# Block transfers cut to the diagonal blocks, and the convolution of v on GpSimd

**Profiler page.** How to read it: one execution, slowest core, us unless ns; L and a number is a source line. 1 busy time by engine, 2 the same in 40 slices (tenths; PEclk the granted TensorE clock), 3 DMA queues, 4 the chain that set the end, 5 groups by cost and what they waited for, 6 DMA issues and landing times. The chain is left out here.

```text
span 1609.7 us, 31643 instructions
## 1 busy us (share of the span) xinstructions
PE 1320.4 (82%) x12724; PEld 953.7 (59%) x12724; DVE 935.3 (58%) x2193; ACT 509.8 (32%) x1137; POOL 481.6 (30%) x413
## 2 busy tenths in 40 slices
PE   2888876965778988989889889898898899885685
PEld 1555554633466666766666667666666676675352
DVE  2878872233567576575675766856757667533222
ACT  0444441214324333243242342433323424222130
POOL 2000003041432433533534335334343353211304
PEclk9899997987889999999999999999999999895797
DMA  5000013631112112021121120211211202112272
GB/s 176 1 1 1 1 42 111 206 92 53 17 31 51 18 35 50 15 38 21 32 50 18 34 49 5 49 19 34 50 18 35 43 10 38 17 22 81 85 218 92
DMA packets 165307, 78.65 MB, mean 49 GB/s; under 512 B 139509, under 2 KB 152844, under 8 KB 165104
## 3 DMA queue, kind: packets, MB, share of 16 engines
q1 hardware_dynamic: 162096, 68.60, 18.7%
q0 software_dynamic: 3072, 8.11, 1.6%
HBM read 57.04 MB, written 24.64 MB: 51 GB/s over the span
## 5 line engine op out<-in xcount | busy, mean ns | idle before, releaser
L1359 PE MATMUL psum<-d_xT,d_w_pair 128*128 128x512 f32 x384 | 184.0, 618 | 7.4 <-DMA d_w_pair<-in_d_w_pair 7.1
L1833 DVE TENSOR_TENSOR d_both<-psum,d_decay_incl 128x512 f32<-128x512 f32 x128 | 82.5, 685 | 96.6 <-PE psum L1418 79.0
L2042 POOL TENSOR_TENSOR d_o_sum_e<-d_o_sum,d_q_floor 128x16 f32<-128x16 f32 x16 | 17.1, 1066 | 401.1 <-DVE d_o_sum L1840 401.1
L1785 DVE SCALAR_TENSOR_TENSOR d_conv_qk<-d_pad,d_w_pair,d_conv_qk 128x1024 f32<-128x1024 f32 x96 | 121.6, 1280 | 19.0 <-ACT d_conv_qk L1670 17.8
L2030 POOL TENSOR_TENSOR d_decay_incl<-d_decay,tri_incl 128x512 f32<-128x512 f32 x64 | 80.3, 1265 | 153.2 <-ACT d_decay L1677 153.2
L1359 PEld LDWEIGHTS psum<-d_xT,d_w_pair 128*128 128x128 f32 x384 | 69.6, 193 | 79.0 <-issue 67.4
L1436 PE MATMUL psum<-d_ident,d_TB 64*64 64x64 f32 x1024 | 48.5, 275 | 70.3 <-DMA d_TB<-image 70.3
L1646 ACT COPY d_pad<-psum 128x512 f32<-128x512 f32 x96 | 56.3, 586 | 155.2 <-PE psum L1359 155.2
L1436 PEld LDWEIGHTS psum<-d_ident,d_TB 64*64 64x64 f32 x1024 | 45.8, 186 | 73.4 <-DMA d_TB<-image 73.4
L336 ACT ACTIVATE a_probs<-psum,a_neg_max 128x256 f32<-128x256 f32 x128 | 59.4, 469 | 75.6 <-DVE a_neg_max L394 74.7
L1681 ACT COPY d_TN<-psum 128x256 f32<-128x256 f32 x128 | 47.6, 372 | 112.5 <-PE psum L1436 106.4
(11 more groups left out here) (211 smaller groups left out, 2954.4 us busy)
## 6 DMA issues: line engine op xcount, KB each, us to landing
m_w_gu<-in_m_w_gu SPq DMA_DIRECT2D x32, 352.0 KB, 5.3
d_w_pair<-in_d_w_pair SPq DMA_DIRECT2D x16, 518.0 KB, 4.8
image<-d_both SPq DMA_DIRECT2D x32, 256.0 KB, 4.2
d_TB<-image SPq DMA_DIRECT2D x32, 256.0 KB, 4.7
m_w_d<-in_m_w_d SPq DMA_DIRECT2D x32, 176.0 KB
m_rows<-slot_rows SPq DMA_DIRECT2D x32, 128.0 KB, 2.7
slot_results<-m_res SPq DMA_DIRECT2D x32, 128.0 KB, 5.3
d_w_out<-in_d_w_out SPq DMA_DIRECT2D x16, 128.0 KB, 4.3
```

What stands on the lines that cost most here:

```text
L1359: last = pe.matmul(PS[:, m % 4, :], w_pair[:, par, w0:w0 + P], xT[:, c, half * 512:(half + 1) * 512], start=(c == 0), stop=(c == KC - 1))
L1785: nc.vector.scalar_tensor_tensor(out=conv_of(par, j), in0=pad[:, j, :, tap:tap + T], scalar=w_pair[:, par, w0:w0 + 1], in1=conv_of(par, j) ...
L1833: nc.vector.tensor_tensor(both[:, par, q, 2 * pairb:2 * pairb + 2], prod, bc(decay_incl[:, q, 2 * pairb:2 * pairb + 2, :], 2, 2), ALU.mult)\
```

**Timings so far.**

| what | value |
|---|---|
| time, median of 3 | 1606.86 us |
| profiled execution: its time, its span | 1611.44 us, 1609.7 us |
| TensorE busy | 1320.4 us (82%) |
| VectorE busy | 935.3 us (58%) |
| ScalarE busy | 509.8 us (32%) |
| GpSimd busy | 481.6 us (30%) |
| granted TensorE clock from 450 to 1430 us | 0.96 of full speed |
| GpSimd product of 128x512 (L2037), mean of one | 1040 ns |
| issue of `small_L`, 512 pieces of 64 bytes (L1307), median | 488 ns |
| issue of `TB`, 1024 pieces of 256 bytes (L1323), median | 641 ns |
| issue to landing of one such `small_L`, of one such `TB`, median | 2.1 us, 4.7 us |

**Task.**

```python
mixed = lax.conv_general_dilated(mixed, conv_w, (1,), [(K_CONV - 1, 0)], ...,   # K_CONV = 4 taps
                                 feature_group_count=CONV_DIM)                  # on q, k and v
...
def step(Sstate, xs):
    q_t, k_t, v_t, g_t, b_t = xs
    Sstate = Sstate * jnp.exp(g_t)[..., None, None]
    kv = jnp.einsum('bhk,bhkv->bhv', k_t, Sstate)
    delta = (v_t - kv) * b_t[..., None]
    Sstate = Sstate + k_t[..., :, None] * delta[..., None, :]
    o_t = jnp.einsum('bhk,bhkv->bhv', q_t, Sstate)
    return (Sstate, o_t)
```

**Change tried.** The 16x16 blocks alone now travel, in eight narrow transfers each way, and the DRAM buffers hold them densely, so that `small_L` and `small_T` move in one contiguous transfer each; `TB`'s other entries are zeroed once on GpSimd. v is projected, copied and started first; its three further taps are a product and a sum each on GpSimd, between `begin` and `norm_out`. VectorE keeps the taps of q and k.

```diff
-PER = D // BLK
+NBLK = P // BLK
+ORDER = (2, 0, 1)
...
                 def send_blocks(n, par):
...
-                    for h, half in enumerate(HALVES):
-                        sp.dma_start(image_L[h].rearrange("x j i -> j x i"),
-                                     LT[half, par, :, :, half].rearrange("p q b t -> p (q b) t"))\
-                            .then_inc(image_L_out, 16)
-                    sp.wait_ge(image_L_out, (n + 1) * 2 * 16)
+                    for blk in range(NBLK):
+                        rows = slice(blk * BLK, (blk + 1) * BLK)
+                        sp.dma_start(blocks_L[blk].rearrange("x j i -> j x i"),
+                                     LT[rows, par, :, :, rows].rearrange("p q b t -> p (q b) t"))\
+                            .then_inc(blocks_out, 16)
+                    sp.wait_ge(blocks_out, (n + 1) * NBLK * 16)
...
-                    for blk in range(PER):
-                        rows, part = slice(blk * BLK, (blk + 1) * BLK), slice(32 * blk, 32 * (blk + 1))
-                        sp.dma_start(small_L[part, :, :], image_L[:, :, rows, rows].rearrange("h x j i -> (h x) j i"))\
-                            .then_inc(small_L_loaded, 16)
+                    sp.dma_start(small_L[:, :, :], blocks_L.rearrange("k x j i -> (k x) j i"))\
+                        .then_inc(small_L_loaded, 16)
...
                 def fetch_blocks(n):
...
-                    for blk in range(PER):
-                        rows, part = slice(blk * BLK, (blk + 1) * BLK), slice(32 * blk, 32 * (blk + 1))
-                        sp.dma_start(image_T[:, :, rows, rows].rearrange("h x j i -> (h x) j i"), small_T[part, :, :])\
-                            .then_inc(small_T_out, 16)
-                    sp.wait_ge(small_T_out, (n + 1) * PER * 16)
+                    sp.dma_start(blocks_T.rearrange("k x j i -> (k x) j i"), small_T[:, :, :])\
+                        .then_inc(small_T_out, 16)
+                    sp.wait_ge(small_T_out, (n + 1) * 16)
...
-                    for h, half in enumerate(HALVES):
-                        sp.dma_start(TB[half, :, :, :].rearrange("p q b t -> p (q b) t"),
-                                     image_T[h].rearrange("x j i -> j x i")).then_inc(TB_loaded, 16)
...
+                    for blk in range(NBLK):
+                        rows = slice(blk * BLK, (blk + 1) * BLK)
+                        c0 = blk * BLK % D
+                        sp.dma_start(TB[rows, :, :, c0:c0 + BLK].rearrange("p q b t -> p (q b) t"),
+                                     blocks_T[blk].rearrange("x j i -> j x i")).then_inc(TB_loaded, 16)
...
             def _(act):
...
-                    start_conv(0)
+                    start_conv(2)
                     run_ahead(2, 3)
                     for hd in range(2):
                         copy_u(p, 2 + hd)
+                    start_conv(0)
+                    run_ahead(4, 5)
                     start_conv(1)
-                    run_ahead(4, 5)
-                    start_conv(2)
...
                     convolve(1, 2, 3)
-                    convolve(2, 1, 2, 3)
...
+                def convolve_v(p, par):
+                    for step in range(1, TAPS):
+                        tap = TAPS - 1 - step
+                        w0 = KC * 4 * P + 2 * TAPS + tap
+                        if step == 1:
+                            pool.wait_ge(v_started, p + 1)
+                        if p > 0 or step > 1:
+                            pool.wait_ge(v_added, p * (TAPS - 1) + step - 1)
+                        pool.tensor_scalar(v_part[:, :, :], pad[:, 2, :, tap:tap + T], w_pair[:, par, w0:w0 + 1],
+                                           None, ALU.mult).then_inc(v_part_done, 1)
+                        pool.wait_ge(v_part_done, p * (TAPS - 1) + step)
+                        pool.tensor_tensor(conv_v[:, :, :], conv_v[:, :, :], v_part[:, :, :], ALU.add)\
+                            .then_inc(v_added, 1)
...
                 pool.memset(pad[:, :, :, :], 0.0).then_inc(pads_zero, 1)
+                pool.memset(TB[:, :, :, :], 0.0).then_inc(blocks_zero, 1)
+                convolve_v(0, 0)
...
                     if n < NP:
                         begin(n)
+                    if n + 1 < NP:
+                        convolve_v(n + 1, (n + 1) % 2)
                     norm_out(p, p % 2)
```

More of the change, by code:

```diff
@@ L1171, in stage_delta @@
         conv_v = sb("conv_v", [P, B, T])
+        v_part = sb("v_part", [P, B, T])
         w_gated = sb("w_gated", [P, H])
@@ L1215, in stage_delta @@
         w_gated_done = sem("w_gated_done")
-        conv_step = [sem(f"conv_step{j}") for j in range(3)]
+        conv_step = [sem(f"conv_step{j}") for j in range(2)]
+        v_started = sem("v_started")
+        v_part_done = sem("v_part_done")
+        v_added = sem("v_added")
         tok_in_psum = sem("tok_in_psum")
@@ L1234, in stage_delta @@
         both_done = sem("both_done")
-        image_zero = sem("image_zero")
-        image_L_out = sem("image_L_out")
+        blocks_zero = sem("blocks_zero")
+        blocks_out = sem("blocks_out")
         small_L_loaded = sem("small_L_loaded")
@@ L1279, in stage_delta @@
         C = [PS[:, 4 + q, 0:B * D].rearrange("p (b t) -> p b t", b=B) for q in range(NG)]
-        image_L, image_T = k.images
+        blocks_L, blocks_T = k.blocks
         def conv_of(par, j):
@@ L1295, in send_blocks @@
                     if n > 0:
-                        sp.wait_ge(small_L_loaded, n * PER * 16)
+                        sp.wait_ge(small_L_loaded, n * 16)
                     sp.wait_ge(both_done, (n + 1) * 2 * NG)
-                    for h, half in enumerate(HALVES):
-                        sp.dma_start(image_L[h].rearrange("x j i -> j x i"),
-                                     LT[half, par, :, :, half].rearrange("p q b t -> p (q b) t"))\
-                            .then_inc(image_L_out, 16)
-                    sp.wait_ge(image_L_out, (n + 1) * 2 * 16)
+                    for blk in range(NBLK):
[4 more added lines that the diff above has]
+                    sp.wait_ge(blocks_out, (n + 1) * NBLK * 16)
                     if n > 0:
                         sp.wait_ge(small_done, n * SMALL_STEPS)
-                    for blk in range(PER):
-                        rows, part = slice(blk * BLK, (blk + 1) * BLK), slice(32 * blk, 32 * (blk + 1))
-                        sp.dma_start(small_L[part, :, :], image_L[:, :, rows, rows].rearrange("h x j i -> (h x) j i"))\
-                            .then_inc(small_L_loaded, 16)
+                    sp.dma_start(small_L[:, :, :], blocks_L.rearrange("k x j i -> (k x) j i"))\
+                        .then_inc(small_L_loaded, 16)
                 def fetch_blocks(n):
@@ L1313, in fetch_blocks @@
                     if n > 0:
-                        sp.wait_ge(TB_loaded, n * 2 * 16)
-                    for blk in range(PER):
-                        rows, part = slice(blk * BLK, (blk + 1) * BLK), slice(32 * blk, 32 * (blk + 1))
-                        sp.dma_start(image_T[:, :, rows, rows].rearrange("h x j i -> (h x) j i"), small_T[part, :, :])\
-                            .then_inc(small_T_out, 16)
-                    sp.wait_ge(small_T_out, (n + 1) * PER * 16)
+                        sp.wait_ge(TB_loaded, n * NBLK * 16)
+                    sp.dma_start(blocks_T.rearrange("k x j i -> (k x) j i"), small_T[:, :, :])\
+                        .then_inc(small_T_out, 16)
+                    sp.wait_ge(small_T_out, (n + 1) * 16)
                     if n > 0:
                         sp.wait_ge(TT_done, ((n - 1) * NL + 1) * NG)
-                    for h, half in enumerate(HALVES):
-                        sp.dma_start(TB[half, :, :, :].rearrange("p q b t -> p (q b) t"),
-                                     image_T[h].rearrange("x j i -> j x i")).then_inc(TB_loaded, 16)
-                sp.dma_start(image_T.rearrange("h x j i -> (h x j i)").rearrange("(p n) -> p n", p=P),
-                             I_["zeros"][:, 0:2 * NG * B * D * D // P]).then_inc(image_zero, 16)
+                    for blk in range(NBLK):
[3 more added lines that the diff above has]
+                                     blocks_T[blk].rearrange("x j i -> j x i")).then_inc(TB_loaded, 16)
                 load_pair(0, 0)
@@ L1331, in _ @@
                 send_blocks(0, 0)
-                sp.wait_ge(image_zero, 16)
+                sp.wait_ge(blocks_zero, 1)
                 fetch_blocks(0)
@@ L1347, in project @@
                 def project(p, par, m):
-                    j, half = m // 2, m % 2
+                    j, half = ORDER[m // 2], m % 2
                     if m == 0:
@@ L1380, in to_tokens @@
                     j, half = m // 2, m % 2
-                    pe.wait_ge(conv_step[j], (p + 1) * TAPS)
+                    if j == 2:
+                        pe.wait_ge(v_added, (p + 1) * (TAPS - 1))
+                    else:
+                        pe.wait_ge(conv_step[j], (p + 1) * TAPS)
```

(34 more changed lines are left out.)

**Forecast.** Transfers were taken to bound the kernel in a middle pair, VectorE closely behind. Savings at the small blocks' load and store and at TB, partly lost, counted 2 us a pair; 15 pairs make 30 us: 1577 us, range 1555 to 1612 us.

**Outcome.** The edit cost 3.8% of the run time.

The kernel after takes 1667.99 us (median of 4 runs, 1665.17 to 1669.57) against 1606.51 us before (4 runs): ratio 1.038, 95% interval 1.036 to 1.040. It is 61.5 us slower, some 4 us for each pair. The profiled execution took 1669.57 us.

A forecast was written before the change was run, and what follows sets the result against it.

The forecast's parts named there:

- That the transfers bound the stage, VectorE closely behind: Middle pair of heads: TensorE waits 4.4 us a pair for TB; VectorE's last taps of v end just after.
- That the load and the store of the small blocks save 1.3 us each and the eight narrow issues change little: Around VectorE's solve: one contiguous issue saves about 1.3 us each; TB by eight issues takes 4.9 us against 5.5.
- That VectorE follows, because v's taps leave it: VectorE in a middle pair: 3.92 us of taps of v leave it, so it keeps up with the 2 us saved.
- That GpSimd takes 12.5 us in idle time and costs nothing but a hardly later normalisation: GpSimd in a pair: six passes of 2.1 us fit into 24.12 us idle, so its normalisation is hardly later.
- The strongest way to slower: Outer transfers grow by 1.8 us each, or GpSimd stretches VectorE's solve: 1622 us; chance of slower overall 0.16.
- the 4.9 us forecast: TB's transfer back in eight narrow issues: seven issues at 0.4 us and a landing, against 5.5 us before.

The follow-up runs named there:

- the kernel with the products alone: As the kernel after, but GpSimd's three sums are left out, so v is convolved with its newest tap only: 1590.91 us, ratio 0.992 to the kernel before.

**Why the prediction was wrong.**

The prediction was 1577 us, faster by 30 us; the kernel became 61.5 us slower. **The main cause: GpSimd's products and sums over 1024 columns hold up VectorE's short inversion steps, which lie on the path to TB, the inverted blocks that TensorE waits for.** The steps and the taps of q and k grew by 126 us in all; the inversion of a pair went from 8.3 to 14.9 us on average, and TensorE's wait for TB from 4.4 to 7.8 us a pair. With the same transfers and GpSimd busy as long on 8 columns (v's further taps left out) the kernel took 1555 us, with v's taps put back on VectorE 1587 us, and with the wide transfers of before beside GpSimd's passes 1741 us (one run).

- *That the transfers bound the stage, VectorE closely behind*: right. TensorE stood still for TB in each pair, before and after.
- *That the load and the store of the small blocks save 1.3 us each and the eight narrow issues change little*: right. In one middle pair the load saved 1.4 us, the store 1.6 us and TB 0.3 us; eight issues took 3.75 us, 0.47 us each where 0.40 was estimated. The outer store, from its first issue to the load behind it, took 4.88 us in most pairs before and 5.02 us after. With v's taps on VectorE the transfers are worth 18 us.
- *That VectorE follows, because v's taps leave it*: the mechanism is right and its size was too small. Leaving v's further taps out of VectorE, with GpSimd on 8 columns in their place, gave 32 us more than the transfers with v's taps on VectorE, 50 us together, where 30 us were counted. With the taps on VectorE, TensorE waited 15.9 us in all for `joined`, a step in the joining of the inverse that VectorE does behind them; with the taps left out that wait was gone. The clock was not counted at all. In one middle pair of each kernel, behind a wait of 4.25 us for TB (before) the granted clock was 0.50 of full speed (1.2 GHz) and TensorE's turning of TB took 3.68 us; behind 1.23 us (narrow transfers, v's taps on VectorE) it was 1.00 (2.4 GHz) and took 2.08 us.
- *That GpSimd takes 12.5 us in idle time and costs nothing but a hardly later normalisation*: **this step failed.** The price was low (2.9 us for a product and about 2.4 us for a sum in place of 2.1 us each, 16 us in all), but that was harmless: TensorE waited 0.2 us in all for v's sums, GpSimd still stood idle for 6.78 us before the normalisation in one middle pair, and with 16.7 us of GpSimd work on 8 columns at the same place the steps took 0.21 us and the wait for TB 2.2 us a pair. What failed is that the forecast's sum put GpSimd's effect on VectorE's steps at nothing, as if idle time were free to fill however near the work is to another engine's critical work. Beside a sum a step of 0.2 us lasted 2.3 us, and the inversion grew by 6.6 us a pair.
- *The strongest way to slower* named two causes, dearer issues or GpSimd's work stretching the inversion, and gave 1 us more a pair, 1622 us. The second was the cause, but its size was too small: the loss was 4 us a pair even after the gain of the transfers, and 136 us in all with the wide transfers kept. Dearer issues did not come: 0.47 us each and not 0.65. The 1.8 us more that this way counted for TB holds against the 4.9 us forecast; against the 5.46 us that TB took before, seven issues of 0.65 us and 2.1 us to land are 1.2 us more.

The trace before held a sign of it. GpSimd's product of 128x1024 in the normalisation took 2644 ns on average there, and 2.75 us in this middle pair, while VectorE ran its last tap of v beside it, until 840.24 us:

```profile
839.25 2.75 POOL L2049 TENSOR_TENSOR d_o_out<-d_o_tok,d_o_rnorm 128x1024 f32<-128x1024 f32 x1
```

In the last two pairs before, where no tap runs beside it, the product took 1.90 us. In all four kernels in which VectorE has no tap of v it takes 1902 ns on average; with the taps back on VectorE it takes 2644 ns again. So by these rows the hold goes both ways: the tap lengthens GpSimd's product.

The Trainium skill, "SBUF — State Buffer", section "Who interferes with whom", states this as a lock: a VectorE instruction with two SBUF inputs contends with a GpSimd instruction that reads SBUF, and the one that issues second blocks until the first finishes. The sums agree: a step issued 0.1 us behind a sum ended with it (854.73 + 2.34 us against 854.63 + 2.36 us), while operations with one operand in PSUM ran in their usual 0.77 us. The products agree only in part: a step was held for the first 1.2 us of a product of 2.9 us, and later steps ran freely beside it. GpSimd's powers of 128x8 disagree: they have their inputs in SBUF and take 1.8 us each, and no step beside them took over 0.27 us. So here the measurement decides. That the number of SBUF inputs is what matters is not shown: it was read from these rows, no kernel changed it by itself, and a copy with one SBUF input was held too (0.88 us instead of 0.29 us beside a product).

**What to carry to other kernels.**

Before work moves to GpSimd, look at what VectorE does in the same microseconds: if those are short dependent steps on the critical path that read SBUF alone, one GpSimd pass over long rows can cost up to its full length (here 2.1 us beside a sum of 2.4 us), not a slowdown in proportion. GpSimd's busy time does not tell: 16.7 us on 8 columns held up no step. Look in the trace before for an operation of either engine that takes longer than its size explains (here 2644 against 1902 ns) while the other works beside it. And two changes in one package can hide each other: with v's taps left on VectorE the transfers gained 18 us, and the package lost 61.5 us.

**What was not expected of the hardware.**

- A GpSimd product with one tensor input, 128x1024 float32, took 2.90 us, longer than the sum of two such tensors at about 2.4 us, yet it held VectorE for a third as long (by estimate 0.67 against 1.96 us on average over the whole layer, from the kernel with the products alone and the kernel after).
- A block load of 512 pieces of 64 bytes in each of four issues took 3.5 us to the use of its data; the same 128 KB in one issue, contiguous on both sides, took 2.1 us. The cost of an issue fell little with the pieces: 0.64 us for 1024 (of 256 bytes), 0.49 us for 512 and 0.45 us for 256 (of 64 bytes), and 0.34 us for the contiguous one.
